# One of four PSUM copies of the attention probabilities: ScalarE to VectorE

## What was changed

The copy of the fourth head (hd = 3) leaves ScalarE's list. VectorE makes it, once in each step, after the masks and maxima of the following step and ahead of the rotations and the norm that stand in that step. ScalarE's three copies and VectorE's one count on separate semaphores, and TensorE waits on both.

```diff
-        probT_ready = c("probT_ready", per=NU, credit=2)
+        probT_ready = c("probT_ready", per=3 * U, credit=1)
+        probT3_ready = c("probT3_ready", per=U, credit=1)
...
                 def turn(b, q, t, hd):
                     pe.wait_ge(prob_ready.sem, prob_ready.done(b, t * HEADS + hd + 1))
-                    pe.wait_ge(probT_ready.sem, probT_ready.freed(b, t * HEADS + hd + 1))
+                    if hd == 1:
+                        pe.wait_ge(probT3_ready.sem, probT3_ready.done(b, t))
+                    else:
+                        pe.wait_ge(probT_ready.sem, probT_ready.done(b, t * 3 + (0, 0, 1, 2)[hd]))
...
-                    pe.wait_ge(probT_ready.sem, probT_ready.done(b, (t + 1) * HEADS))
+                    pe.wait_ge(probT_ready.sem, probT_ready.done(b, (t + 1) * 3))
+                    pe.wait_ge(probT3_ready.sem, probT3_ready.done(b, t + 1))
...
                         copy(b, q, u, 1)
                         copy(b, q, u, 2)
-                        copy(b, q, u, 3)
                 run(a, front, main)
...
+                def copy_last(b, q, t):
+                    hd, w = HEADS - 1, (t + 1) * P
+                    v.wait_ge(turned.sem, turned.done(b, t * HEADS + hd + 1))
+                    v.wait_ge(o_ready.sem, o_ready.freed(b, t + 1))
+                    v.tensor_copy(probT[t % 2][:, hd, 0:t + 1, :],
+                                  PT[hd % 2][:, 0:w].rearrange("p (m n) -> p m n", n=P))\
+                        .then_inc(probT3_ready.sem, 1)
...
                         elif nxt:
                             mask(*nxt, 0, range(HEADS))
                             peak(*nxt, 0)
+                        copy_last(b, q, u)
                         if nxt and u == 0:
                             rotate(*nxt, 0)
```

## The program it belongs to

```python
h = _rmsnorm(x, ln1_w)
q = (h @ wq.T).reshape(Bx, Tx, NH, HD).transpose(0, 2, 1, 3)
k = (h @ wk.T).reshape(Bx, Tx, NKV, HD).transpose(0, 2, 1, 3)
v = (h @ wv.T).reshape(Bx, Tx, NKV, HD).transpose(0, 2, 1, 3)
q = q * cos + _rotate_half(q) * sin
k = k * cos + _rotate_half(k) * sin
...
scores = jnp.einsum('bhtd,bhsd->bhts', q, k) / jnp.sqrt(jnp.float32(HD))
scores = jnp.where(causal[None, None], scores, jnp.float32(-1e+30))
att = jax.nn.softmax(scores, axis=-1)
y = jnp.einsum('bhts,bhsd->bhtd', att, v).transpose(0, 2, 1, 3).reshape(Bx, Tx, Cx)
x = x + y @ wo.T
```

## Where the time went without the edit

| what | value |
|---|---|
| time, median of 3 runs | 4903.14 us (4901.56 to 4903.89) |
| the profiled execution: its time, and its span | 4907.63 us, 4905.7 us |
| busy over the span: PE, DVE, ACT, POOL | 93%, 51%, 41%, 6% |
| busy in the 330 us from 3600 to 3930: PE, DVE, ACT, POOL | 255.44, 189.66, 210.59, 82.48 us |
| granted TensorE clock from 3600 to 3930 | 0.97 |
| copies of turned probabilities (L2180) | 256, first at 3560.7, last at 3951.6 us |

### Its profile

How to read it: one execution, slowest core, us unless ns; L and a number is a source line. 1 busy time by engine, 2 the same in 40 slices (tenths; PEclk the granted TensorE clock), 3 DMA queues, 4 the chain that set the end, 5 groups by cost and what they waited for, 6 DMA issues and landing times. The chain is left out here.

```text
span 4905.7 us, 83791 instructions
## 1 busy us (share of the span) xinstructions
PE 4549.2 (93%) x28835; PEld 3690.4 (75%) x28835; DVE 2477.6 (51%) x9118; ACT 2025.6 (41%) x5839; POOL 307.0 (6%) x508
## 2 busy tenths in 40 slices
PE   8899988788899999999999989999877779999999
PEld 5688875566677778999999966777644468888888
DVE  3355558677555554444443334444455555555555
ACT  1244434444333333444444424555466643333332
POOL 1000000011000000000000000000022200000000
PEclk9999999999899999999999979999999999999999
DMA  4000000000000000000000000000000000000000
GB/s 148 0 0 0 0 1 0 0 0 0 1 0 0 0 0 1 1 1 1 1 1 1 1 1 0 0 0 0 1 1 0 0 3 5 5 5 5 5 5 7
DMA packets 31656, 24.95 MB, mean 5 GB/s; under 512 B 4250, under 2 KB 28882, under 8 KB 30932
## 3 DMA queue, kind: packets, MB, share of 16 engines
q1 hardware_dynamic: 30052, 20.94, 1.4%
q10 hardware_dynamic: 1392, 1.38, 0.1%
HBM read 18.12 MB, written 4.19 MB: 5 GB/s over the span
## 5 line engine op out<-in xcount | busy, mean ns | idle before, releaser
L703 PEld LDWEIGHTS psum<-r_L_W,m_hF 128*128 128x128 f32 (+1 forms) x6144 | 764.6, 192 | 111.1 <-issue 47.1
L703 PE MATMUL psum<-r_L_W,m_hF 128*128 128x128 f32 (+1 forms) x6144 | 775.8, 276 | 12.3 <-ACT m_hF L764 12.3
L1483 PE MATMUL psum<-l_hz,r_W_hhT 128*128 128x128 f32 (+2 forms) x4096 | 603.7, 288 | 13.9 <-DVE l_hz L1692 8.8
L1483 PEld LDWEIGHTS psum<-l_hz,r_W_hhT 128*128 128x128 f32 x4096 | 505.0, 194 | 91.7 <-DVE l_hz L1692 38.5
L759 ACT ACTIVATE m_gate<-psum 128x512 f32<-128x512 f32 (+1 forms) x384 | 229.4, 597 | 619.3 <-PE psum L192 617.8
L862 DVE SCALAR_TENSOR_TENSOR m_acc<-psum,m_c,m_acc 128x128 f32<-128x128 f32 x1344 | 378.5, 345 | 178.4 <-PE psum L703 171.8
L192 PE MATMUL psum<-m_z_high,m_W_high 128*128 128x512 f32 (+1 forms) x1024 | 437.7, 427 | 29.7 <-DVE m_W_low L830 15.1
L808 DVE TENSOR_TENSOR m_hF<-psum,m_gate 128x512 f32<-128x512 f32 (+1 forms) x384 | 262.5, 689 | 388.2 <-ACT m_gate L759 384.9
L192 PE MATMUL psum<-m_z_high,m_W_low 128*128 128x512 f32 (+1 forms) x1024 | 405.8, 396 | 0.0
L192 PE MATMUL psum<-m_z_low,m_W_high 128*128 128x512 f32 (+1 forms) x1024 | 405.7, 396 | 0.0
L764 ACT ACTIVATE m_hF<-psum,r_L_b 128x512 f32<-128x512 f32 x384 | 252.6, 687 | 336.6 <-PE psum L192 214.0
(11 more groups left out here) (291 smaller groups left out, 7497.1 us busy)
## 6 DMA issues: line engine op xcount, KB each, us to landing
r_X<-in_x SPq DMA_DIRECT2D x16, 256.0 KB, 4.4
out_x<-r_X SPq DMA_DIRECT2D x16, 256.0 KB, 2.2
r_L_W<-in_L_w1T SPq DMA_DIRECT2D x1, 1364.0 KB
r_L_W<-in_L_w3T SPq DMA_DIRECT2D x1, 1364.0 KB
r_adj_t<-in_adj_t ACTq DMA_DIRECT2D x1, 1024.0 KB, 6.2
r_L_W<-in_L_w2T SPq DMA_DIRECT2D x8, 128.0 KB
r_WihT<-in_WihT SPq DMA_DIRECT2D x1, 1024.0 KB
r_WhhT<-in_WhhT SPq DMA_DIRECT2D x1, 1024.0 KB
```

The source lines that it names most:

```text
L703: ins = pe.matmul(Y[e % 2][:, t * P:(t + 1) * P], hF[e % 2 * C + j][0:size, t * P:(t + 1) * P], w["W2"][0:size, e, j, :], start=(j == 0), ...
L1483: return pe.matmul(gate(par, n, c0, c0 + wide), res["W_hhT"][:, n * D:(n + 1) * D], hz[:, t % 2, h0:h0 + wide], start=False, stop=True, sk ...
```

## On the chip

The edit cost 0.76% of the run time.

The changed kernel takes 4941.15 us (median of 4 runs, 4936.2 to 4944.3) against 4903.52 us for the kernel before (4 runs, 4901.56 to 4905.49): the ratio is 1.0076, with a 95% interval of 1.0058 to 1.0093. It is slower by about 38 us. The profiled execution took 4936.2 us, with a span of 4934.2 us.

A forecast was written before the change was run, and what follows sets the result against it. The prediction took the attention's chain between engines, not any engine's load, as the bound. Delays of 3.5 us a sequence less 0.7 us, over 14 sequences, add about 40 us: 4943 us, slower, range 4915 to 4963 us.

The forecast's parts named there:

- the chain from engine to engine: Attention stage: a sequence passes from TensorE to VectorE or ScalarE and back, so list order counts more than engine load.
- delays of 0.5, 1.9 and 1.1 us: Attention steps 1, 2 and 3: output projection's start, last rotation and turning of h come later, 3.5 us a sequence together.
- slack and ScalarE's earlier exponentials: Attention, each sequence: ScalarE's earlier exponentials and other slack should give back about 0.7 us.
- 14 sequences at 2.8 us: Attention: 14 full sequences, each 2.8 us longer, make about 40 us in all.
- all other stages stay as they were: Outside the attention: not stated in the prediction, whose sum counts only attention sequences, about 40 us.
- The other side: Attention: ScalarE sets the pace in more steps, half of 1.7 us kept in 16 sequences, about 4889 us; over 0.2% faster: 0.06.

## Review

### Why the prediction came near, and where its sum was wrong

The main cause of the slowdown is the order of VectorE's list: the copy, and the wait for the fourth head to be turned, stand ahead of the rotations and the scaling of h, for which TensorE waits. It costs 56.8 us in the attention stage. With the copy put behind that work in the same step, the attention takes 416.5 us, as before the change (416.7), in place of 473.5, and the kernel 4882.22 us in place of 4941.15. The measured +38 us is that loss of 57 to 59 us less some 22 us that the last stage, the mixture behind the attention, gained for a reason that has nothing to do with attention. A sequence below is one of the attention's 16, and its steps are numbered 0 to 3.

- *Forecast: the chain from engine to engine sets the pace, and ScalarE's load does not.* Right. With three copies instead of four on ScalarE, and VectorE's copy put at the end of its step, a sequence at the full granted clock takes 24.84 us, against 24.85 to 24.96 with all four on ScalarE. The Trainium skill, page "PSUM — Partial Sum Buffer", section "Engine vs sequencer instructions", calls the queues of ScalarE, VectorE and GpSimd strictly first in, first out. The trace agrees: after the change VectorE sat 1.26 us at the copy while a rotation whose input was ready stood behind it.
- *Forecast: delays of 0.5, 1.9 and 1.1 us in steps 1, 2 and 3, one behind another.* Right in place and nearly in size: in one sequence the gap ahead of the output projection grew by 0.41 us (0.48 in another), step 2 by 1.79 and step 3 by 1.04. With step 2's copy alone moved back, the sequence lost 1.78 us, so they do add. A VectorE that only waits for the head, and copies nothing, already costs 1.7 us a sequence.
- *Forecast: slack and ScalarE's earlier exponentials give back 0.7 us of the 3.5.* This step failed; the forecast had read the 0.7 us from no row. In that sequence the three delays sum to 3.24 us and it grew by 3.12: 0.1 us came back. ScalarE's relief turned into longer waits, 122.0 us instead of 102.0 in 330 us of the attention.
- *Forecast: 14 sequences at 2.8 us, 40 us in all.* Undersized. The mean sequence grew by 3.75 us, of which 0.63 us go with the granted clock (0.95 instead of 0.97), which the sum had left out. The 12 sequences measured lost 45.0 us together, and the attention's two ends around them 11.8, in all 56.8.
- *Forecast: all other stages stay as they were, which the sum took without a word.* Wrong by 22.0 us. In the kernel before, VectorE paused 3.2 to 3.4 us at each of six loop starts in the last stage; after, 0.5 us. The kernel before with 50 tiny memsets added to VectorE's list ahead of that loop, nothing else, lost the same pauses and took 4884.41 us.
- *The other side, that ScalarE sets the pace, keeps half of 1.7 us a sequence and the kernel ends near 4889 us.* Nothing of it was seen. ScalarE's busy time fell by 1.0 us a sequence (16.01 to 15.02), and even with the order made harmless a sequence gained no more than some 0.1 us.

That 4943 us came so near is luck: two errors nearly cancel, an attention loss taken 17 us too small, and a gain of 22 us elsewhere that was not foreseen. With the 56.8 us alone the kernel would have taken about 4960 us, near the upper end of the range.

### What to carry to other kernels

Before work moves to an engine that looks idle, ask what its list holds behind the place where the work lands: an instruction that waits holds up everything behind it, and a wait of 1.3 us ahead of a rotation cost more than the copy itself. Put moved work behind whatever the pacing engine waits for, and count the gain only where the relieved engine was the one waited for. Where a change shifts code, compare the stages that it does not touch as well; a difference there is not the change's idea, and it can hide half of its cost or its gain.

### What the runs showed of the hardware

The start of a loop can cost VectorE 3.2 to 3.4 us or 0.5 us by where the loop stands in its instruction list. The loop has some 335 instructions; beginning at place 4230, 4246 or 4260 of the program as built it paused 3.2 to 3.4 us a turn, at place 4280 0.5 us, in kernels whose last stage is the same. The profile calls such a pause "issue", and one of the two queues of instruction loads moved 0.84 to 0.85 MB with the pauses and 0.61 MB without them.

The Trainium skill, page "Runtime: NRT & Kernel Launch", section "Instruction fetch mechanics", says that most engines hold two blocks of 256 instructions, TensorE more, and that a taken branch to a target outside them must wait for a fetch. The runs agree in kind: the pause stands at the loop's branch and hangs on its place. An estimate from that page of the Trainium skill: 335 instructions lie in two blocks or in three by where they begin, and a block's edge between places 4261 and 4280 would put the loop into three blocks from the first three places and into two from the last. No run here shows where the edges are, so the blocks as the reason stay unproven; that the place decides is shown.

TensorE's granted clock fell behind four of the six pauses of the kernel before. In one of them TensorE stood idle for 2.51 us, and the clock went from 1.00 ahead of it (2.4 GHz) to 0.63 in the 3 us behind it and 0.80 in the next 3, with 0.50 (1.2 GHz) from 4104 to 4107 us. Behind the other two the clock stayed at 1.00, though TensorE had been idle for 2.35 and 2.44 us, against 2.40 to 2.51 us at the four. In the attention, too, delays came with a lower clock: with the added waits alone, a sequence took 26.68 us at 1.00 and 27.93 us at 0.94. Why one sequence or one pause kept the full clock and the next did not is left open.
